# Second layer's front: the last two projections of TensorE and ScalarE are issued ahead of the first group's turned keys

### What is the reference?

```python
def _l2norm(t, eps=1e-12):
    return t * jax.lax.rsqrt(jnp.sum(t * t, axis=-1, keepdims=True) + eps)
mu = jnp.mean(x, axis=-1, keepdims=True)
var = jnp.mean(jnp.square(x - mu), axis=-1, keepdims=True)
xn = (x - mu) * jax.lax.rsqrt(var + LN_EPS) * ln_w + ln_b
qkv = xn @ w_qkv
q, k, v = jnp.split(qkv, 3, axis=-1)
...
q = _l2norm(q)
k = _l2norm(k)
sim = jnp.einsum('bhid,bhjd->bhij', q, k) * COSINE_SIM_SCALE
...
attn = jax.nn.softmax(sim, axis=-1)
```

### What does the change do?

Only the order of issue on TensorE and ScalarE changes; VectorE's order, all operations, sizes and banks stay. TensorE no longer turns the first group's queries and keys between the third group's projection and the fourth group's `third_norm`. It first turns the fourth group's rows, then the first group's queries, then runs the fourth group's projection, and only then the first group's keys; the queries and keys of groups two to four follow. On ScalarE `projected(2)` moves ahead of `all_terms(1, 1)`, which goes before `root(2)` and `normed(3)`, and `projected(3)` moves between the two halves of `all_terms(2, ...)`. `queries_turned(0)`, `(1)` and `(2)` also stand one place earlier or later, as the diff shows.

```diff
@@ ScalarE @@
             third_norm(0)
             normed(0)
             third_norm(1)
-            for g in range(GROUPS):
-                if g == 2:
-                    normed(g + 1)
-                projected(g)
-                if g < 2:
-                    normed(g + 1)
-                root(g)
-                if 2 <= g < 2:
-                    normed(g + 1)
-                if g >= 2:
-                    queries_turned(g - 2)
-                all_terms(g, 0, s_part1)
-                if g + 2 < GROUPS:
-                    third_norm(g + 2)
-                all_terms(g, 1, s_part2)
-            queries_turned(GROUPS - 2)
+            projected(0)
+            normed(1)
+            root(0)
+            all_terms(0, 0, s_part1)
+            third_norm(2)
+            all_terms(0, 1, s_part2)
+            projected(1)
+            normed(2)
+            root(1)
+            all_terms(1, 0, s_part1)
+            third_norm(3)
+            projected(2)
+            all_terms(1, 1, s_part2)
+            root(2)
+            normed(3)
+            queries_turned(0)
+            all_terms(2, 0, s_part1)
+            projected(3)
+            all_terms(2, 1, s_part2)
+            root(3)
+            queries_turned(1)
+            all_terms(3, 0, s_part1)
+            queries_turned(2)
+            all_terms(3, 1, s_part2)
             act.preload_act_table(ACT.Exp)
             queries_turned(GROUPS - 1)
@@ TensorE @@
             for g in range(GROUPS):
                 third_norm(g)
-                project1(g)
-                if g >= 2:
-                    turn_queries(g - 2)
-                    turn_keys(g - 2)
-            turn_queries(GROUPS - 2)
-            turn_keys(GROUPS - 2)
-            turn_queries(GROUPS - 1)
-            turn_keys(GROUPS - 1)
+                if g < GROUPS - 1:
+                    project1(g)
+            for g in range(GROUPS):
+                turn_queries(g)
+                if g == 0:
+                    project1(GROUPS - 1)
+                turn_keys(g)
             pe.wait_ge(s_qtc, GROUPS)
             pe.wait_ge(s_vqc, GROUPS)
```

### What does the profiler show before the change?

How to read it: one execution, slowest core, us unless ns; L and a number is a source line. 1 busy time by engine, 2 the same in 40 slices (tenths; PEclk the granted TensorE clock), 3 DMA queues, 4 the chain that set the end, 5 groups by cost and what they waited for, 6 DMA issues and landing times.

```text
span 288.7 us, 5147 instructions; the slowest of 8 cores (286.6 to 288.7 us)
## 1 busy us (share of the span) xinstructions
PE 240.3 (83%) x1823; PEld 161.5 (56%) x1823; DVE 184.7 (64%) x606; ACT 153.3 (53%) x287; POOL 90.9 (31%) x106
## 2 busy tenths in 40 slices
PE   1457999999994969942767878999779999999995
PEld 0235755644442346841757762334456888888885
DVE  1888987497544630069974673144385777799776
ACT  4256357334543421203576869999724454856552
POOL 6258235734411080013321008678640000140000
PEclk9998999999998699975555559999986999999999
DMA  5999930006108970043000000646500252000001
GB/s 123 288 334 338 343 125 2 0 2 234 58 0 283 309 286 0 5 114 125 1 0 0 1 2 8 212 114 184 145 1 0 68 148 80 1 0 3 0 0 39
DMA packets 9433, 28.69 MB, mean 99 GB/s; under 512 B 1144, under 2 KB 3768, under 8 KB 8384
## 3 DMA queue, kind: packets, MB, share of 16 engines
q1 hardware_dynamic: 9408, 28.36, 31.3%
HBM read 28.08 MB, written 0.28 MB: 98 GB/s over the span
## 4 chain that ended last, share of the span: by engine, by line
PE 55%; DVE 20%; ACT 13%; POOL 5%; issue 4%; DMA 2%; DVEq 0%; SPq 0%; ACTq 0%; POOLq 0%
PE pair L1930 15%; PE pair L1944 7%; ACT PROB L896 7%; PE pair L1593 5%; PE pair L1604 5%; DVE STATS L968 5%; POOL RSTD L584 3%; PE pair L1750 3%; PE pair L1732 3%; DVE MV L977 2%; DMA X<-in_x 2%; PE pair L1695 2%; ACT KQS L838 2%; DVE H L1226 2%; PE pair L1843 1%
## 5 line engine op out<-in xcount | busy, mean ns | idle before, releaser
L674 POOL TENSOR_TENSOR WPART<-WG,WPART 128x512 fp32r<-128x512 f32 x24 | 31.2, 1332 | 63.9 <-ACT WPART L932 35.6
L1930 PE MATMUL pair<-FTPART,WPART 128*128 128x512 f32 x180 | 48.4, 407 | 0.4 <-DVE RL L1360 0.4
L584 POOL TENSOR_TENSOR RSTD<-VAR,HALF 128x4 f32<-128x4 f32 x25 | 26.4, 1056 | 63.3 <-DVE VAR L982 63.0
L1930 PEld LDWEIGHTS pair<-FTPART,WPART 128*128 128x128 f32 x180 | 35.5, 198 | 8.1 <-issue 0.4
L920 ACT ACTIVATE PROB<-pair 128x512 f32<-128x512 f32 x32 | 19.1, 598 | 26.0 <-PE pair L1930 25.1
L896 ACT ACTIVATE PROB<-pair 128x1024 f32<-128x1024 f32 x34 | 31.4, 1125 | 1.5 <-PE pair L1843 1.5
L1409 DVE TENSOR_TENSOR PROB<-pair,PROB 128x512 f32<-128x512 f32 x32 | 22.1, 690 | 13.7 <-ACT PROB L920 9.4
L1944 PE MATMUL pair<-HPART,WPART 128*128 128x512 f32 x84 | 23.6, 389 | 0.0
L1403 DVE TENSOR_TENSOR HPART<-PROB,HPART 128x512 fp32r<-128x512 f32 x32 | 22.7, 711 | 0.1
L1328 DVE CAST WPART<-WG 128x1536 fp32r<-128x1536 f32 x7 | 8.0, 1154 | 22.0 <-DMA WG<-in_wd 22.0
L926 ACT ACTIVATE HPART<-PROB 128x512 fp32r<-128x512 f32 x32 | 20.1, 628 | 1.3 <-DVE PROB L1409 1.2
(11 more groups left out here) (262 smaller groups left out, 477.9 us busy)
## 6 DMA issues: line engine op xcount, KB each, us to landing
W<-in_w SPq DMA_DIRECT2D x4, 2048.0 KB, 23.4
LATE<-in_w SPq DMA_DIRECT2D x4, 2048.0 KB, 11.6
WG<-in_wg SPq DMA_DIRECT2D x8, 256.0 KB, 3.1
WG<-in_wu SPq DMA_DIRECT2D x8, 256.0 KB, 3.9
WG<-in_wd SPq DMA_DIRECT2D x8, 256.0 KB, 4.7
VQ<-shares SPq DMA_DIRECT2D x8, 256.0 KB, 3.8
X<-in_x SPq DMA_DIRECT2D x4, 256.0 KB, 9.0
SECOND<-in_second SPq DMA_DIRECT2D x1, 656.0 KB, 12.5
```

Of the source, the lines that this page charges most:

```text
L584: rstd = pool.tensor_tensor(RSTD[:, g, :], VAR[:, g, :], HALF[:, :], ALU.pow)
L674: i = pool.tensor_tensor(WPART[1][:, m % RING, k, :], WG[:, m % 2, k, :], WPART[0][:, m % RING, k, :], ALU.subtract)
L1930: i = pe.matmul(bank, WPART[w][:, m % RING, k, P * c:P * (c + 1)], of[f][:, :], start=(step == 0), stop=(step == 2))
```

### How fast was the old version?

| | before |
|---|---|
| time, median of 3 runs | 291.09 us (290.34 to 291.55) |
| profiled execution: time, span of its slowest core | 290.5 us, 288.7 us (core 6) |
| TensorE matmul busy | 240.3 us (83%) |
| VectorE busy | 184.7 us (64%) |
| ScalarE busy | 153.3 us (53%) |
| GpSimd busy | 90.9 us (31%) |
| granted TensorE clock, 148 to 172 us | 0.50 of full speed |

### What did the forecast say?

No engine was taken as full: a chain of waits alternating between ScalarE, VectorE and TensorE at clock 0.50 bounds the changed region. 291.1 + 2.2 is 293.3, taken as 293.2 us, range 291.7 to 294.5.

### Did it help?

Run time went up by 0.65%.

| | before | after |
|---|---|---|
| time, median of 10 runs each | 291.59 us | 293.70 us (293.01 to 294.26) |
| ratio after to before | | 1.0065, 95% interval 1.004 to 1.009 |
| profiled execution: time, span of its slowest core | 290.5, 288.7 us (core 6) | 294.26, 292.5 us (core 7) |
| TensorE matmul busy | 240.3 us | 238.8 us |
| VectorE busy | 184.7 us | 183.5 us |

The change makes the kernel slower, by 0.65% or 1.9 us; the two medians lie 2.1 us apart. The two spans may not simply be subtracted: on the slowest core of after, the third group's turn (the last piece of TensorE work ahead of the changed region) starts at 149.78 us, on that of before at 147.69.

A forecast was written before the change was run, and what follows sets the result against it.

The forecast's parts named there:

- The main cause: VectorE copies the first group's late-turned keys before summing the fourth group's squares; the last queries, keys and attention come 2.2 us later.
- The earlier projection: TensorE's fourth-group projection, behind ScalarE's norm, copies, terms, root and FT, starts near 159.7 instead of 160.05: 0.35 us gained.
- The blocked sum: VectorE's sum of the fourth group's squares, behind the key copy, starts near 166.3 instead of 164.35, about 2.0 us later.
- 2.2 us for the first score: Start of attention: the last queries and keys come 2.2 us later, from the late sum plus about 0.3 on ScalarE.
- its strongest way to the other side: TensorE: denser matmuls bring the full clock forward, giving back some 2.3 us, for 291.0; chance of faster 0.05, within 0.5% 0.15.
- The second small term: ScalarE copies the third group's queries between the two halves of the fourth group's terms: about 0.3 us more.
- nothing follows behind the first score: From attention on: nothing behind gives the 2.2 us back, since attention waits for the last queries and keys; carried whole to the end.

### Why was the prediction right?

The forecast was slower by 2.1 us, to 293.2; the kernel takes 293.70 us, a ratio of 1.0065 (1.004 to 1.009), which is 1.9 us. Times below are counted from the third group's turn of normalised rows, TensorE's last work ahead of the changed region. "The stretch" is from there to the first score of attention.

**The main cause, shown.** The first scores come 1.3 us later. TensorE turns the first group's keys behind the fourth group's projection, no longer in the pause between the third and the fourth group's projections. VectorE takes the copy of these keys ahead of the fourth group's sum of squares, so the whole fourth group waits for a copy that it does not need. From the third group's turn to the first score the median over the cores goes from 24.42 to 25.75 us. With these keys alone turned ahead of the projection again it was 24.84. With TensorE's new order alone, on two cores where the first, third and fourth groups' key turns took 1.91 us each, it was 26.58 and 26.59 against 24.48 on a core of before with turns of 1.91 us. With eight matmuls of unused result in TensorE's gaps ahead of the last two groups' query turns, which brought the full clock in both orders, it was 25.44 against 23.69 on two cores of like clock.

**The earlier projection, right and small.** The prediction said that the projection would start 0.35 us earlier; it started 0.43 us earlier. Ahead of it ScalarE does its longer list first (a norm of 1.5 us, copies, terms, root and FT), and that eats nearly all of the lead that was meant to be won.

**The blocked sum, right at the clock of before.** The prediction had the sum of squares 2.0 us late, from a copy that starts when the key turn ends. On the two cores of the changed kernel where that turn took 1.91 us, the sum was 1.9 us late (18.57 against 16.65 in the median of before). With TensorE's order alone, where the projection starts a little later, it was 2.11 us late at 0.50. On the slowest core of the changed kernel it was 1.28 us late.

**The step that was mis-sized: 2.2 us for the first score, measured 1.37 on the slowest core and 1.33 in the median.** The sum took 1.91 us for each key turn, that is a constant clock. On the slowest core of the changed kernel the clock rose from 0.50 to 1.00 in the turn behind the projection that began at 161.71 us: the first three key turns took 1.29, 1.07 and 1.06 us, the last 1.91 again. The prediction had this as its strongest way to the other side, from a row of 1.06 us on another core, but as something that would happen wholly or not at all. It happened in part. The first turn gave back 0.62 us and the earlier projection 0.08 more than forecast, which is the 0.7 us between the forecast and the measured delay of the sum. The second small term was mis-sized too: the copy of the third group's queries between the two halves of the terms was put at 0.3 us. It held the second half back by 0.09 us on this core, where the clock was full, and by 0.30 on a core of the changed kernel where it was not yet.

**A step that was wrong: that nothing follows behind the first score.** The prediction carried the delay to the end unchanged. But the full clock did not last. On six of eight cores it was 0.50 again when attention started, and these needed 45.1 us from the first score to the first expert matmul, against 43.4 on the two that kept it. With the added matmuls, and the full clock, six cores of the changed kernel needed 43.4 to 43.7. Before, only one core needed 45.1, and four 43.4. From the first score to the end of the span the median of the cores went from 115.79 to 116.86 us, +1.07. The slowest core pays less of it, since that of before already had a slow start: 116.53 us there and 116.87 after. So the two wrong sizes nearly cancel: 1.37 us of stretch and 0.34 of what follows are 1.7 us on the slowest cores, beside the measured 1.9. In the medians of the eight cores they are 1.33 and 1.07, together 2.4 us, of which the longer stretch is the larger part. The near hit on the total is in part luck.

**The clock is not the whole cause.** With the full clock brought about around the first score by the added matmuls, the changed kernel came down to the time of the kernel before (ratio 0.9999, 0.9941 to 1.0057), which alone would look like proof that only the clock counts. The kernel before gained from the same matmuls too (0.9963, 0.993 to 0.9996), and its stretch stayed 1.5 us shorter in the median. The two ratios' intervals overlap; it is the stretches in the traces that separate the causes. The Trainium skill, in "TensorE: Matmul & The Clock Gate", Part 1, says that "the default state is throttled, and activity releases the throttle". The traces agree in part: in the changed kernel the clock rose in the key turn behind 3.5 us of unbroken projections on six of eight cores, and it was full at the first score on all cores once the gaps between the turns were filled. But in the kernel before 5.86 us of unbroken projections and turns left it at 0.50 on core 6:

```profile
160.05:165.91 5.86, 5.86 (x36) 5.60 (x36) 4.46 (x9) 4.56 (x13) 0.00 (x0) 0.50 0.00 1
```

**ScalarE's half was costed only in passing.** With ScalarE's new order alone the stretch was 25.35 us, 0.93 more than before, since ScalarE idles 2.38 us for the fourth group's projection while the third group's second terms are ready to be computed. Behind the sum of squares the prediction had only the 0.3 us of the query copy for ScalarE, which measured 0.30 there. In the full change this lies beside TensorE's delay (25.75 together), so leaving it out did no harm to the sum.

**What stays open.** With the fourth group's sum put ahead of the first group's key copy on VectorE the stretch was 0.88 us shorter at the same clock, yet the time did not fall clearly (median 292.91 us, ratio 1.0084, 1.0048 to 1.012). Runs of one kernel differ by more than that (291.20 to 295.44 us here, 291.29 to 295.48 with the first group's keys turned ahead of the projection); whether this hid the gain was not tried. How far apart the changed kernel's time would be from the other's at one constant clock all through is open too.

### What carries over to other kernels?

When one engine's work is moved earlier, look for what was moved behind it, and then read the program order of every engine whose order was not touched: a small copy that used to be ready early can hold up the critical group, as here 1.2 us of copy in front of a 0.5 us sum. A pause of an engine in a chain of waits is where deferred work belongs; work taken out of it (here the first group's key turn, which stood between two projections) comes back on the path. Where TensorE is sparse and its clock moves between two levels, compare stretches on cores of like clock, and price both the gain of a rise and the loss if it does not last into the next stage.

### What did the runs show of the hardware?

The clock fell although TensorE's gaps were short: between the changed kernel's last turns on core 7 the gaps were 1.10, 1.45 and 1.71 us, it was busy 2.22 us of the 4 from 168 to 172, and the mean granted clock was down from 1.00 to 0.57 in the next four. With four matmuls of unused result in each of two such gaps, in either order, it was 0.94 to 1.00 in the 3 us before the first score and 1.00 in the 6 us behind it, on all eight cores. In the kernel before, that made the whole kernel faster, 0.9963 (0.993 to 0.9996), though it adds only work.

One weight load can set the time of a single core. With the first group's keys turned ahead of the fourth projection again, one core needed 48.5 us from the first score to the first expert matmul, where the others had 43.9 to 44.9. Its chain of waits went through the load of a weight block, its rounding on VectorE, and the last attention sums, whose reciprocal stands behind that rounding:

```profile
206.01 4.68 DMA WG<-in_wd
...
210.72 0.96 DVE WPART L1336
211.68 0.10 DVE RD L1327
```

The same piece, a load of 4.5 to 5.6 us and then the rounding and the reciprocal, stands in the chain of five more cores: with TensorE's order alone (47.5 us from the first score to the first expert matmul), with ScalarE's alone (47.2), and with the added matmuls in the changed kernel (47.0 and 49.1) and in the kernel before (45.7). It is a second wait of the same form as the one studied, a needed step in program order behind one whose input comes late; it is also a reason why the slowest core's time scatters more than the stretches do.
